# Row 0's degree sums on ScalarE from a second, row-wise copy; row 0's epilogue late in row 1; constant products ahead of the first loads, piecewise first chunks, and an end in four parts

## Chip, cores and metric

The kernel runs on one core of a Trainium2 chip. The metric is device microseconds of one execution. Below, PE is TensorE (PEld its weight loads), ACT is ScalarE, DVE is VectorE, POOL is GpSimd, and SP is the sync engine, whose queue issues most transfers (DMAs).

## What is computed

Two graph layers on 4096 nodes with 256 features; `adj` is a 4096x4096 float32 matrix, used as dense.

```python
h = x @ W0.T + b0
x = layernorm(x + adj @ h)
deg = adj.sum(axis=1)
dis = (deg + 1e-8) ** -0.5
a_norm = dis[:, None] * adj * dis[None, :]
x = layernorm(x + (a_norm @ x) @ W1.T + b1)
```

## The kernel before

The 4096 destination nodes are cut into 8 rows of 512 (`ROWS`, `WIDE`). Both layers run over them, so there are 16 rows of work; the text counts them 0 to 15 (`g` in the code), layer 0 first. Within a row the source nodes come in 8 chunks (`CH`) of 4 blocks of 128 (`JB`). A chunk's adjacency is 128 partitions x 2048 float32 (1 MB), loaded by SP's queue into one of 4 buffers `raw`, in rows of 8 KB.

Products are made in a split form: ScalarE casts `raw` to `adj_hi` (one of 2 slots), VectorE subtracts to get `adj_lo`; features have `feat_hi` and `feat_lo` too. For each chunk TensorE makes 24 products of 512 columns into `gathered`: 8 of `feat_hi` with `adj_hi`, 8 of `feat_lo` with `adj_hi` (then `hi_used` rises and ScalarE may cast the chunk after next into that slot), 8 of `feat_hi` with `adj_lo` (then `chunk_used` rises and VectorE may write the low part of the chunk after next). The order of each engine is written out by hand, with semaphores between engines.

Behind chunk 0 of a row TensorE does the linear step of the row before (`finish`, 24 products of 256 columns into `lin`). It needs `gath_hi` (ScalarE) and `gath_lo` (VectorE) of that row's sums. In layer 0 VectorE also adds up the row's degrees from `raw`: one addition (`add_degrees`) per chunk, the last of them in the next row's chunk 0, followed by two folds (`fold_degrees`), a turn (`turn_degrees`) and a trip through DRAM. A load into `raw` waits for the addition that reads its buffer. The epilogue of the row before is spread over the row: on VectorE half of the sums at chunk 2 and half at chunk 3 (`sum_rows`), `moments` at 4, `scales` at 5; on ScalarE `roots` at 5 and four normalisations (`normalise`) at 6.

Chunks 0 and 1 of row 0 come in eight pieces (`EARLY` = 2). After the last row the linear step runs per half of the features, and each block of 128 nodes is then normalised and stored.

## Time and profile before

| | us |
|---|---|
| median of three runs | 761.22 (760.83 to 761.59) |
| the profiled execution's own time | 761.48 |
| its span | 759.7 |
| TensorE busy | 746.0 (98%) |
| VectorE busy | 557.7 (73%) |
| ScalarE busy | 324.3 (43%) |
| data moved | 143.80 MB, mean 189 GB/s |

The span is what the profile covers; 1.8 us of the execution lie outside it. Busy shares are averages over rows with different loads: VectorE is busy about all the time in layer 0, and about half in layer 1.

### The profile page before, as it was taken

What the parts mean: (1) busy time and instruction counts of PE and PEld (TensorE: products, weight loads), DVE (VectorE), ACT (ScalarE), POOL (GpSimd) and SP (SyncE); (2) the same over time, 40 slices, a digit from 0 to 9 for tenths busy, and PEclk for the clock granted to TensorE, in tenths of its full rate; (3) what the DMA queues carried; (4) which work ended last, traced back from release to release, by engine and by line L of the source; (5) the groups of instructions that cost most, each with busy time, mean ns of one, the idle gap of its engine ahead of it and who ended that gap; (6) DMA issues with size and microseconds to landing.
All of it is one profiled execution on the core that took longest, in us unless ns stands there. A gap on an engine that the chain in (4) does not pass through costs nothing.

```text
span 759.7 us, 9344 instructions
## 1 busy us (share of the span) xinstructions
PE 746.0 (98%) x3456; PEld 624.5 (82%) x3456; DVE 557.7 (73%) x591; ACT 324.3 (43%) x292; POOL 0.2 (0%) x4
## 2 busy tenths in 40 slices
PE   6999999999999999999999999999999999999996
PEld 5788888888888888888888888888888888888885
DVE  6899999888998989999799554735646455554644
ACT  5643634424353343533576344353442434334342
POOL 0000000000000000000000000000000000000000
PEclk9999999999999999999999999999999999999998
DMA  8954545545454464545456545465455645455410
GB/s 301 381 189 174 216 154 204 197 167 198 168 186 167 169 217 167 179 153 203 185 201 243 216 158 208 167 228 187 166 193 188 226 166 194 177 208 201 168 74 28
DMA packets 34084, 143.80 MB, mean 189 GB/s; under 512 B 8337, under 2 KB 16529, under 8 KB 17937
## 3 DMA queue, kind: packets, MB, share of 16 engines
q1 hardware_dynamic: 34064, 143.54, 52.4%
q8 instruction: 13, 0.21, 0.1%
q14 instruction: 7, 0.05, 0.0%
HBM read 139.26 MB, written 4.26 MB: 189 GB/s over the span
## 4 chain that ended last, share of the span: by engine, by line
PE 96%; DMA 1%; SPq 1%; ACT 1%; DVE 0%; issue 0%; DVEq 0%
PE gathered L587 90%; PE lin L616 6%; DMA raw<-adj_t 1%; SPq L210 0%; SPq L209 0%; ACT adj_hi L249 0%; DVE summed L564 0%; ACT done L351 0%; DVE stats L569 0%; PE gathered L616 0%; DVE mean_var L575 0%; ACT root L345 0%; SPq L212 0%; DVE rstd L572 0%; DVEq L563 0%
## 5 line engine op out<-in xcount | busy, mean ns | idle before, releaser
L362 DVE TENSOR_TENSOR adj_lo<-raw,adj_hi 128x2048 fp32r<-128x2048 f32 x126 | 288.3, 2289 | 146.2 <-ACT adj_hi L249 144.8
L249 ACT CAST adj_hi<-raw 128x2048 fp32r<-128x2048 f32 x126 | 241.2, 1914 | 316.0 <-PE gathered L587 290.8
L587 PE MATMUL gathered<-adj_hi,feat_hi 128*128 128x512 f32 x1024 | 256.6, 391 | 7.1 <-ACT adj_hi L297 6.0
L587 PE MATMUL gathered<-adj_hi,feat_lo 128*128 128x512 f32 x1024 | 255.9, 390 | 0.0
L587 PE MATMUL gathered<-adj_lo,feat_hi 128*128 128x512 f32 x1024 | 255.9, 390 | 0.0
L587 PEld LDWEIGHTS gathered<-adj_hi,feat_hi 128*128 128x128 f32 x1024 | 191.8, 189 | 46.7 <-ACT adj_hi L297 6.0
L587 PEld LDWEIGHTS gathered<-adj_lo,feat_hi 128*128 128x128 f32 x1024 | 192.8, 188 | 40.1
L587 PEld LDWEIGHTS gathered<-adj_hi,feat_lo 128*128 128x128 f32 x1024 | 192.8, 188 | 40.1
L375 DVE TENSOR_TENSOR deg_acc<-deg_acc,raw 128x2048 f32<-128x2048 f32 x48 | 109.6, 2283 | 0.0
L256 ACT CAST gath_hi<-gathered 128x1024 fp32r (+1 forms) x15 | 15.3, 1017 | 82.4 <-PE gathered L587 82.4
L410 DVE TENSOR_TENSOR gath_lo<-gathered,gath_hi 128x1024 fp32r<-128x1024 f32 x15 | 18.1, 1209 | 34.3 <-ACT gath_hi L256 34.3
L616 PE MATMUL lin<-w_hi,gath_hi 128*128 128x256 f32 x124 | 35.1, 283 | 0.1
L616 PE MATMUL lin<-w_hi,gath_lo 128*128 128x256 f32 x124 | 35.1, 283 | 0.0
L616 PE MATMUL lin<-w_lo,gath_hi 128*128 128x256 f32 x124 | 35.1, 283 | 0.0
L616 PEld LDWEIGHTS lin<-w_hi,gath_hi 128*128 128x128 f32 x124 | 23.7, 191 | 0.9 <-issue 0.2
L616 PEld LDWEIGHTS lin<-w_lo,gath_hi 128*128 128x128 f32 x124 | 23.7, 191 | 0.6
L616 PEld LDWEIGHTS lin<-w_hi,gath_lo 128*128 128x128 f32 x124 | 23.7, 191 | 0.0
L437 DVE BATCH_NORM_STATS2 stats<-summed 128x6 f32<-128x256 f32 x60 | 22.3, 414 | 0.0
L371 DVE TENSOR_TENSOR deg_acc<-raw 128x2048 f32<-128x2048 f32 x8 | 18.3, 2284 | 0.0
L265 ACT ACTIVATE rows<-summed,shift,rstd 128x256 f32 (+1 forms) x32 | 16.7, 591 | 3.1 <-DVE shift L455 3.1
L423 DVE SCALAR_TENSOR_TENSOR summed<-bias,deg,lin 128x256 f32<-128x256 f32 x32 | 13.9, 475 | 1.4 <-DVE deg L404 1.3
L265 ACT ACTIVATE done<-summed,shift,rstd 128x256 f32<-128x256 f32 x28 | 14.5, 591 | 0.0
(48 smaller groups left out, 157.3 us busy)
## 6 DMA issues: line engine op xcount, KB each, us to landing
raw<-adj_t SPq DMA_DIRECT2D x126, 1024.0 KB, 4.9
out<-done SPq DMA_DIRECT2D x7, 512.0 KB, 3.6
rows<-x SPq DMA_DIRECT2D x6, 512.0 KB, 10.2
raw<-adj_t SPq DMA_DIRECT2D x8, 256.0 KB, 4.7
rows<-x SPq DMA_DIRECT2D x8, 128.0 KB, 4.1
done<-w_t SPq DMA_DIRECT2D x1, 512.0 KB, 12.6
deg_four<-deg_turned SPq DMA_DIRECT2D x32, 2.0 KB, 1.6
out<-done SPq DMA_DIRECT2D x4, 128.0 KB, 1.7
```

Source lines behind the costliest of these rows:

```text
L249: nc.scalar.copy(adj_hi[:, k % SPLIT, :], raw[:, k % RAW, :]).then_inc(hi_ready, 1)
L256: nc.scalar.copy(gath_hi[:, :], gathered[:, g % 2, :]).then_inc(gath_hi_ready, 1)
L265: last = nc.scalar.activation(into, summed[:, b, :], ACT.Identity, bias=shift[:, b:b + 1], scale=rstd[:, b:b + 1])
L362: nc.vector.tensor_tensor(adj_lo[:, k % SPLIT, :], raw[:, k % RAW, :], adj_hi[:, k % SPLIT, :].bitcast(F32), ALU.subtract).then_inc(lo_rea ...
L371: nc.vector.tensor_tensor(deg_acc[:, :], raw[:, 0, :], raw[:, 1, :], ALU.add).then_inc(deg_added, 1)
L375: nc.vector.tensor_tensor(deg_acc[:, :], deg_acc[:, :], raw[:, k % RAW, :], ALU.add).then_inc(deg_added, 1)
L410: nc.vector.tensor_tensor(gath_lo[:, :], gathered[:, g % 2, :], gath_hi[:, :].bitcast(F32), ALU.subtract).then_inc(gath_lo_ready, 1)
L423: nc.vector.scalar_tensor_tensor(summed[:, b, :], bias[:, 0, :], deg[:, b:b + 1], lin[:, b, :], ALU.mult, ALU.add).then_inc(lin_read, 1)
L437: nc.vector.bn_stats(stats[:, b, :], summed[:, b, :]).then_inc(row_stats, 1)
L587: return nc.tensor.matmul(half(gathered, parity, h, WIDE), half(feat, k * JB + j, h, P), half(adjacency, k % SPLIT, j, WIDE), start=start, ...
L616: last = nc.tensor.matmul(into, gath[:, columns], half(w, layer, h, F), start=(h == 0 and gath is gath_hi and w is w_hi), stop=(h == FH - ...
```

## The change

- Start: `x` is laid out so that a load of several blocks has one contiguous run per partition. Block 0 of `x` is loaded by ScalarE's queue and cast by VectorE. Three chunks come in pieces (`EARLY` = 3). TensorE first makes 9 products of constants, which are read by nobody.
- Row 0's degrees: VectorE's additions, folds and turn for row 0 are gone. Row 0 of `adj` is loaded a second time as 16 row-wise strips of 128x1024 (0.5 MB each) by GpSimd's queue, from the landing of chunk 4 (`GATE`) on, into five places (`strip_raw`, `summed`, `deg_acc`), of which three are used again. ScalarE sums each strip along its columns by the accumulator output of a copy: 0 behind chunk 5's cast, 1 and 2 behind 6, 3 to 5 behind 7, then two per chunk in row 1. Loads of row 0 and 1 wait for low splits and no longer for additions of row 0; the weights are loaded behind chunk 7.
- Row 1: the epilogue of row 0 moves to chunks 5 and 6 (sums) and 7 (moments, roots, scales, normalisations).
- End: the last chunk's products, the casts, the splits and the linear step go by quarters of 256 columns; the last block is normalised on VectorE, and the last four stores, before all issued by SP, are issued by SP (blocks 0, 1, 3) and by ScalarE (block 2).

```diff
-EARLY = 2
+EARLY = 3
+GATE = 4
+WARM = 9
...
+        strip_at = [0, 1, 2, 3, 4] + [(d - 5) % 3 for d in range(5, STRIPS)]
...
+                load_piece(0)
+                sp.dma_start(rows[:, 1, :], x[:, 1, :]).then_inc(x_first_loaded[1], 16)
+                load_piece(1)
+                sp.dma_start(rows[:, 2:JB, :], x[:, 2:JB, :]).then_inc(x_loaded[0], 16)
+                load_piece(2)
+                load_piece(3)
+                for k in range(1, CH):
+                    blocks = slice(k * JB, (k + 1) * JB)
+                    sp.dma_start(rows[:, blocks, :], x[:, blocks, :]).then_inc(x_loaded[k], 16)
+                    if k < EARLY:
+                        for q in range(k * JB, (k + 1) * JB):
+                            load_piece(q)
+                        continue
                     if k >= RAW:
-                        sp.wait_ge(deg_added, max(k - RAW, 1))
+                        sp.wait_ge(lo_ready, k - RAW + 1)
                     load_chunk(0, 0, k)
-                    if k == 5:
+                    if k == CH - 1:
                         sp.dma_start(w_raw, w_t.rearrange("l p h o -> p l (h o)")).then_inc(w_loaded, 16)
                         sp.dma_start(bias[:, :, :], biases.partition_broadcast(P)).then_inc(bias_loaded, 16)
-                with sp.Fori(1, ROWS) as g:
+                load_row_layer0(1)
+                with sp.Fori(2, ROWS) as g:
                     load_row_layer0(g)
...
-                def row(g, layer):
-
+                def sum_strips(strips):
+
+                    for d in strips:
+                        act.wait_ge(strip_loaded[d], 16)
+                        nc.scalar.activation(strip(d), strip(d), ACT.Copy,
+                                             accum_out=deg_cols[:, d % QUADS, d // QUADS:d // QUADS + 1]
+                                             ).then_inc(strip_summed, 1)
+
+                def row(g, layer, first=False):
+
+                    at_roots, at_normalise = (7, 7) if first else (5, 6)
                     for k in range(CH):
                         if k == 1:
                             split_gathered(g - 1)
                         split_chunk(g, k)
-                        if k == 5:
+                        if first and k < 5:
+                            sum_strips(range(6 + 2 * k, 8 + 2 * k))
+                        if k == at_roots:
                             roots(g - 1, layer)
-                        if k == 6:
+                        if k == at_normalise:
                             normalise(g - 1, g - 1 - layer * ROWS, layer)
...
+                act.dma_start(rows[:, 0, :], x[:, 0, :]).then_inc(x_first_loaded[0], 16)
...
+                    if k == 5:
+                        sum_strips([0])
                     if k == 6:
-                        act.wait_ge(w_loaded, 16)
-                        split_w(0)
+                        sum_strips([1, 2])
+                act.wait_ge(w_loaded, 16)
+                split_w(0)
+                sum_strips([3, 4, 5])
                 act.wait_ge(constants_ready, 1)
-                row(1, 0)
+                row(1, 0, first=True)
...
+                act.wait_ge(block_done, 3)
+                act.dma_start(out_v[ROWS - 1, :, 2, :], done[:, 2, :]).then_inc(out_stored, 16)
...
+                def row(g, layer, features=False, first=False):
+
+                    degrees = layer == 0 and not first
+                    sums, at_moments, at_scales = ((5, 6), 7, 7) if first else ((2, 3), 4, 5)
                     for k in range(CH):
                         if features:
                             split_features(k)
-                        if k == 4:
+                        if k == at_moments:
                             stats_written(g - 1)
                         split_chunk(g, k)
+                        if k == 0 and degrees and not features:
+                            add_degrees(g - 1, CH - 1)
+                            fold_degrees(g - 1)
+                            turn_degrees(g - 1)
                         if k == 0:
-                            if degrees and not behind:
-                                add_degrees(g - 1, CH - 1)
-                                fold_degrees(g - 1)
-                                turn_degrees(g - 1)
                             split_gathered(g - 1)
-                            if degrees and behind:
-                                add_degrees(g - 1, CH - 1)
-                                fold_degrees(g - 1)
-                                turn_degrees(g - 1)
-                        if k > 0 and degrees and not features:
+                        if k == 0 and features:
+                            add_degrees(g - 1, CH - 1)
+                            fold_degrees(g - 1)
+                            turn_degrees(g - 1)
+                        if first and k == at_moments:
+                            moments(g - 1)
+                        if k > 0 and layer == 0 and not features:
                             add_degrees(g, k - 1)
-                        if k == 2 and degrees:
-                            sum_degrees(g - 1)
-                        if k == 2:
+                        if k == sums[0]:
+                            if layer == 0:
+                                sum_degrees(g - 1)
                             sum_rows(g - 1, g - 1 - layer * ROWS, layer, range(0, IB // 2))
-                        if k == 3:
+                        if k == sums[1]:
                             sum_rows(g - 1, g - 1 - layer * ROWS, layer, range(IB // 2, IB))
-                        if k == 4:
+                        if k == at_moments and not first:
                             moments(g - 1)
-                        if k == 5:
+                        if k == at_scales:
                             scales(g - 1, g - 1 - layer * ROWS, layer)
...
+                nc.vector.memset(gath_lo[:, 0:WIDE].bitcast(F32), 1.0).then_inc(warm_ready, 1)
...
+                dve.wait_ge(x_first_loaded[0], 16)
+                nc.vector.tensor_copy(feat_hi[:, 0, :], rows[:, 0, :]).then_inc(first_feat_ready, 1)
+                dve.wait_ge(first_feat_ready, 1)
...
+                end_moments_of(1)
+                end_shift_of(0)
+                split_part(3)
+                end_rstd_of(1)
+                end_shift_of(1)
+                end_sum(2)
+                end_stats_of(2)
...
+                end_shift_of(3)
+                dve.wait_ge(end_shift, 4)
+                nc.vector.tensor_scalar(done[:, 3, :], summed[:, 3, :], rstd[:, 3:4], shift[:, 3:4],
+                                        ALU.mult, ALU.add).then_inc(last_done, 1)
+
+            @block.gpsimd
+            def _(pool):
+                pool.wait_ge(raw_loaded[GATE % RAW], 16 * (GATE // RAW + (GATE % RAW >= EARLY)))
+                for d in range(STRIPS):
+                    users = [e for e in range(d) if strip_at[e] == strip_at[d]]
+                    if users:
+                        pool.wait_ge(strip_summed, users[-1] + 1)
+                    pool.dma_start(strip(d), adj_first[d]).then_inc(strip_loaded[d], 16)
 
...
+                pe.wait_ge(warm_ready, 1)
+                for _ in range(WARM):
+                    nc.tensor.matmul(lin[:, 0:2, :], gath_lo[:, 0:P], gath_lo[:, 0:WIDE], start=True, stop=True)
+                pe.wait_ge(first_feat_ready, 1)
...
+                product_part(0)
+                product_part(1)
+                pe.wait_ge(part_lo_ready, 1)
+                product_part(2)
                 pe.wait_ge(lin_read, IB * g)
-                for h in range(FH):
-                    pe.wait_ge(half_hi_ready, h + 1)
-                    pe.wait_ge(gath_lo_ready, g + h + 1)
-                    for b in range(IB):
+                pe.wait_ge(part_lo_ready, 2)
+                for b in (0, 1):
+                    for h in range(FH):
                         last = linear_half(b, h, 1, last_lin[b])
-                        if h == FH - 1:
-                            last.then_inc(lin_ready, 1)
+                    last.then_inc(lin_ready, 1)
+                product_part(3)
+                pe.wait_ge(part_lo_ready, 3)
+                for b in (2, 3):
+                    linear_half(b, 0, 1, last_lin[b])
+                pe.wait_ge(part_lo_ready, 4)
+                for b in (2, 3):
+                    linear_half(b, 1, 1, last_lin[b]).then_inc(lin_ready, 1)
...
+    adj_first = np.ascontiguousarray(
+        np.asarray(adj)[:WIDE].reshape(IB, P, QUADS, STRIP).transpose(0, 2, 1, 3)).reshape(STRIPS, P, STRIP)
```

ScalarE's order from row 0's last cast of features to chunk 1 of row 1 (`adj_hi<-raw` is the cast of a chunk, `w_hi` the weight cast, `gath_hi` that of row 0's sums). Before:

```order
L306 CAST feat_hi<-rows 128x1024 [waits x_loaded7]
L249 CAST adj_hi<-raw 128x2048 [waits lo_ready,hi_used,raw_loaded3]
L249 CAST adj_hi<-raw 128x2048 [waits hi_used,lo_ready,raw_loaded0,constants_ready]
L256 CAST gath_hi<-gathered 128x1024 [waits chunk_used]
L249 CAST adj_hi<-raw 128x2048 [waits lo_ready,hi_used,raw_loaded1]
```

The same stretch of the change (`strip_raw`, `summed` and `deg_acc` with `deg_cols` are the sums of strips):

```order
L371 CAST feat_hi<-rows 128x1024 [waits x_loaded7]
L294 CAST adj_hi<-raw 128x2048 [waits lo_ready,hi_used,raw_loaded3]
L346 CAST w_hi<-done 128x512 [waits w_loaded]
L327 ACTIVATE deg_acc,deg_cols<-deg_acc 128x1024 [waits strip_loaded3]
L327 ACTIVATE deg_acc,deg_cols<-deg_acc 128x1024 [waits strip_loaded4]
L327 ACTIVATE strip_raw,deg_cols<-strip_raw 128x1024 [waits strip_loaded5]
L294 CAST adj_hi<-raw 128x2048 [waits hi_used,lo_ready,raw_loaded0,constants_ready]
L327 ACTIVATE strip_raw,deg_cols<-strip_raw 128x1024 [waits strip_loaded6]
L327 ACTIVATE summed,deg_cols<-summed 128x1024 [waits strip_loaded7]
L301 CAST gath_hi<-gathered 128x1024 [waits chunk_used]
L294 CAST adj_hi<-raw 128x2048 [waits lo_ready,hi_used,raw_loaded1]
```

The weight cast and three strips now stand ahead of the cast of row 1's chunk 0, and two strips ahead of `gath_hi`.

ScalarE's order at the end of row 1, from chunk 5's cast to the first cast of the loop over rows from 2 on. Before:

```order
L249 CAST adj_hi<-raw 128x2048 [waits lo_ready,hi_used,raw_loaded1]
L274 ACT_TABLE_LOAD
L274 ACTIVATE root<-deg,eps 128x4 [waits row_moments]
L275 ACTIVATE root<-mean_var,eps 128x4
L249 CAST adj_hi<-raw 128x2048 [waits lo_ready,hi_used,raw_loaded2]
L265 ACTIVATE rows<-summed,shift,rstd 128x256 [waits shift_ready]
L265 ACTIVATE rows<-summed,shift,rstd 128x256 x3
L249 CAST adj_hi<-raw 128x2048 [waits lo_ready,hi_used,raw_loaded3]
L313 UNCONDITIONAL_BRANCH
L313 ISA
L247 ISA [waits raw_loaded0]
L249 CAST adj_hi<-raw 128x2048 [waits lo_ready,hi_used]
```

Of the change, from chunk 7's cast (`raw_loaded3`) on:

```order
L294 CAST adj_hi<-raw 128x2048 [waits lo_ready,hi_used,raw_loaded3]
L319 ACT_TABLE_LOAD
L319 ACTIVATE root<-deg,eps 128x4 [waits row_moments]
L320 ACTIVATE root<-mean_var,eps 128x4
L310 ACTIVATE rows<-summed,shift,rstd 128x256 [waits shift_ready]
L310 ACTIVATE rows<-summed,shift,rstd 128x256 x3
L382 UNCONDITIONAL_BRANCH
L382 ISA
L292 ISA [waits raw_loaded0]
L294 CAST adj_hi<-raw 128x2048 [waits lo_ready,hi_used]
```

The roots and normalisations have moved behind the row's last cast, directly ahead of the cast of row 2's chunk 0.

VectorE's order in the change, from the second half of the sums at chunk 6 to the scales:

```order
L510 SCALAR_TENSOR_TENSOR summed<-bias,deg,lin 128x256 [waits lin_ready] x2
L520 TENSOR_TENSOR summed<-summed,rows 128x256 [waits lin_read] x2
L524 BN_STATS stats<-summed 128x6 [waits row_summed] x2
L445 TENSOR_TENSOR adj_lo<-raw,adj_hi 128x2048 [waits chunk_used,hi_ready,row_stats]
L533 BN_AGGR mean_var<-stats 128x2 x4
L460 TENSOR_TENSOR deg_acc<-deg_acc,raw 128x2048 [waits deg_added]
L539 RECIPROCAL dis<-root 128x4 [waits root_ready]
L540 RECIPROCAL rstd<-root 128x4
L542 SCALAR_TENSOR_TENSOR shift<-mean_var,rstd 128x4 [waits rstd_ready]
```

Behind them stands, as in every row of this loop before, the string at the start of row 2:

```order
L444 REGISTER_ALU [waits hi_ready]
L445 TENSOR_TENSOR adj_lo<-raw,adj_hi 128x2048 [waits chunk_used]
L459 ISA
L460 TENSOR_TENSOR deg_acc<-deg_acc,raw 128x2048 [waits deg_added]
L465 ISA
L466 TENSOR_TENSOR deg_acc<-deg_acc 128x1024 [waits deg_added]
L471 TENSOR_TENSOR deg_part<-deg_acc 128x512 [waits deg_quad_ready,deg_folded]
L478 TENSOR_REDUCE deg_quad<-deg_part 128x4x4 [waits deg_ready,deg_part_ready]
L497 ISA [waits gath_hi_ready]
L497 TENSOR_TENSOR gath_lo<-gathered,gath_hi 128x1024
```

Its first split waits for ScalarE's cast of row 2's chunk 0, and the split of row 1's sums (`gath_lo`) comes last in it; only what precedes the string has moved.

## Rows read from the trace of the kernel before

**Rows 1.** The page: span, and TensorE's busy time, share and instructions.
```profile
span 759.7 us, 9344 instructions
PE 746.0 (98%) x3456; PEld 624.5 (82%) x3456; DVE 557.7 (73%) x591; ACT 324.3 (43%) x292; POOL 0.2 (0%) x4
```

**Rows 2.** Chain that ended last: start us, duration us, what.
```profile
20.74 38.37 PE gathered L587 x168
59.11 2.87 PE lin L616 x24
61.98 43.55 PE gathered L587 x192
...
105.53 2.87 PE lin L616 x24
```

**Rows 3.** Timeline of row 0: start, duration, engine, line, instruction [idle before].
```profile
0.74 0.39 SPq L209 DMA_DIRECT2D rows<-x  x1
...
1.20 0.42 SPq L210 DMA_DIRECT2D raw<-adj_t  x1
...
5.06 0.41 ACT L296 CAST feat_hi<-rows 128x256 fp32r<-128x256 f32 x1 [3.04 <-DMA raw<-adj_t]
5.37 0.61 ACT L297 CAST adj_hi<-raw 128x512 fp32r<-128x512 f32 x1
...
6.03 1.22 PE L587 MATMUL gathered<-adj_hi,feat_hi 128*128 128x512 f32 x2 [6.03 <-ACT adj_hi L297]
...
10.46 1.05 PE L587 MATMUL gathered<-adj_lo,feat_hi 128*128 128x512 f32 x2
...
12.28 0.62 PE L587 MATMUL gathered<-adj_lo,feat_hi 128*128 128x512 f32 x2
...
22.81 1.92 ACT L249 CAST adj_hi<-raw 128x2048 fp32r<-128x2048 f32 x1 [1.18 <-DMA raw<-adj_t]
```

**Rows 4.** Busy time by stretch; at the end granted clock, DMA share, GB/s.
```profile
0.00:20.00 20.00, 13.66 (x48) 10.73 (x48) 11.65 (x20) 10.96 (x19) 0.20 (x4) 1.00 0.89 306
20.00:38.00 18.00, 17.26 (x76) 14.31 (x77) 16.67 (x9) 11.45 (x9) 0.00 (x0) 1.00 1.02 380
...
142.50:144.50 2.00, 2.00 (x10) 1.69 (x9) 2.00 (x2) 0.00 (x0) 0.00 (x0) 1.00 1.00 422
```

**Rows 5.** Timeline of VectorE in row 1, chunks 2 to 5.
```profile
67.41 0.18 DVE L404 TENSOR_REDUCE deg<-deg_four 128x4 f32<-128x16 f32 x1
...
69.75 2.27 DVE L362 TENSOR_TENSOR adj_lo<-raw,adj_hi 128x2048 fp32r<-128x2048 f32 x1
...
76.37 2.29 DVE L362 TENSOR_TENSOR adj_lo<-raw,adj_hi 128x2048 fp32r<-128x2048 f32 x1
...
80.78 0.37 DVE L446 BATCH_NORM_AGGREGATE mean_var<-stats 128x2 f32<-128x6 f32 x4
...
85.45 0.17 DVE L452 RECIPROCAL dis<-root 128x4 f32<-128x4 f32 x1
```

**Rows 6.** Timeline of ScalarE in row 1: chunk 4's cast, normalisations, chunk 6's cast.
```profile
72.55 1.92 ACT L249 CAST adj_hi<-raw 128x2048 fp32r<-128x2048 f32 x1 [4.91 <-DMA raw<-adj_t]
...
85.92 2.08 ACT L265 ACTIVATE rows<-summed,shift,rstd 128x256 f32<-128x256 f32 x4 [1.96 <-DVE shift L455]
87.90 1.90 ACT L249 CAST adj_hi<-raw 128x2048 fp32r<-128x2048 f32 x1
```

**Rows 7.** Timeline of VectorE around the start of row 2.
```profile
94.93 2.29 DVE L362 TENSOR_TENSOR adj_lo<-raw,adj_hi 128x2048 fp32r<-128x2048 f32 x1 [0.24 <-ACT adj_hi L249]
...
102.08 1.19 DVE L410 TENSOR_TENSOR gath_lo<-gathered,gath_hi 128x1024 fp32r<-128x1024 f32 x1
103.20 2.29 DVE L362 TENSOR_TENSOR adj_lo<-raw,adj_hi 128x2048 fp32r<-128x2048 f32 x1
```

**Rows 8.** Timeline of the end: last chunk's first product of the halves, last normalisations.
```profile
744.37 0.39 PE L587 MATMUL gathered<-adj_hi,feat_lo 128*128 128x512 f32 x1
...
756.45 1.12 ACT L351 ACTIVATE done<-summed,shift,rstd 128x256 f32<-128x256 f32 x2
```

More of the change, by code:

```diff
@@ L113, in graph_layers @@
         feat_lo_ready = sem("feat_lo_ready")
+        warm_ready = sem("warm_ready")
+        first_feat_ready = sem("first_feat_ready")
         piece_hi_ready = sem("piece_hi_ready")
@@ L122, in graph_layers @@
         constants_ready = sem("constants_ready")
+        strip_loaded = [sem(f"strip_loaded{d}") for d in range(STRIPS)]
+        strip_summed = sem("strip_summed")
         deg_added = sem("deg_added")
@@ L337, in _, with split_part @@
                 act.wait_ge(lin_ready, IB * g)
-                for h in range(FH):
-                    act.wait_ge(half_summed, h + 1)
-                    nc.scalar.copy(gath_hi[:, h * WIDE:(h + 1) * WIDE],
-                                   half(gathered, g % 2, h, WIDE)).then_inc(half_hi_ready, 1)
-                for b in range(IB + 1):
-                    if b < IB:
-                        act.wait_ge(row_moments, IB * g + b + 1)
-                        nc.scalar.activation(root[:, 0, b:b + 1], mean_var[:, b, 1:2], ACT.Sqrt,
-                                             bias=eps[:, 0:1]).then_inc(root_ready, 1)
-                    if b == 0:
-                        act.wait_ge(out_stored, 16 * (ROWS - 1))
-                    else:
-                        act.wait_ge(shift_ready, g + b)
-                        nc.scalar.activation(done[:, b - 1, :], summed[:, b - 1, :], ACT.Identity,
-                                             bias=shift[:, b - 1:b], scale=rstd[:, b - 1:b]
-                                             ).then_inc(block_done, 1)
+                def split_part(q):
+                    act.wait_ge(part_summed, q + 1)
+                    nc.scalar.copy(gath_hi[:, part(*parts[q])],
+                                   gathered[:, g % 2, part(*parts[q])]).then_inc(part_hi_ready, 1)
@@ new lines, in end_root_of, with end_normalise @@
+                def end_root_of(b):
+                    act.wait_ge(end_moments, b + 1)
+                    nc.scalar.activation(root[:, 0, b:b + 1], mean_var[:, b, 1:2], ACT.Sqrt,
+                                         bias=eps[:, 0:1]).then_inc(end_root, 1)
+                def end_normalise(b):
+                    act.wait_ge(end_shift, b + 1)
+                    nc.scalar.activation(done[:, b, :], summed[:, b, :], ACT.Identity,
+                                         bias=shift[:, b:b + 1], scale=rstd[:, b:b + 1]).then_inc(block_done, 1)
@@ L536, in _ @@
                 dve.wait_ge(bias_loaded, 16)
-                row(1, 0)
+                row(1, 0, first=True)
                 with dve.Fori(2, ROWS) as g:
@@ new lines, in end_sum, with end_stats_of @@
+                def end_sum(b):
+                    dve.wait_ge(lin_ready, IB * g + b + 1)
+                    nc.vector.scalar_tensor_tensor(
+                        summed[:, b, :], last_lin[b], dis[:, N // P - IB + b:N // P - IB + b + 1],
+                        rows[:, N // P - IB + b, :], ALU.mult, ALU.add).then_inc(end_summed, 1)
+                def end_stats_of(b):
+                    dve.wait_ge(end_summed, b + 1)
+                    nc.vector.bn_stats(stats[:, b, :], summed[:, b, :]).then_inc(end_stats, 1)
```

210 lines of the change are left out of this document (130 added, 80 removed).

## The prediction

> **What bounds the kernel now.** I read the page first: TensorE (PE) is busy 746.0 of the 759.7 us of the span, 98% [rows 1]. The chain of work that ended last says when it isn't [rows 2]. From 20.74 on it is TensorE without a break. The 192 products of a row take 43.55 us and the linear step of the row before 2.87, so a row takes 46.42 and sixteen take 742.7. The chain's first TensorE piece (168 products, ending at 59.11) includes chunk 0 of row 1, 24 products or 5.44 us; row 0's products therefore end at 53.67. They need 43.55, so the start loses 10.1. The end takes the other 6.9 (759.7 - 742.7 - 10.1). Only these 17.0 us can be won. Everything else is cover, and can only be lost.
>
> The timeline of the start splits the 10.1 [rows 3]. The first products start at 6.03, after the first adjacency piece (issued second, at 1.20) has landed and two casts have followed, from 5.06 and 5.37. A pair of products then starts every 0.85 us, each taking twice the 0.227 of later: that is 1.2 GHz for 512 columns, although the granted clock of this stretch reads 1.00 [rows 4]. From near 10.9 on it is 0.227, the 2.4 GHz level. The 48 products of chunks 0 and 1 take 13.66 us [rows 4], 2.8 more than at full pace, and end at 19.69. Then TensorE waits 1.05 for chunk 2's cast, until 20.74, and that cast waited for its data.
>
> The windows show why [rows 4]: the DMA engines are busy to a share of 0.89 in the first 20 us and 1.02 up to 38; they moved 306 and 380 GB/s. In a stretch that moves only adjacency, in rows of 8 KB, they reach 422. Row 0 is thus close to its data as well as to TensorE.
>
> In row 1 I read VectorE (DVE) and ScalarE (ACT) beside the chain [rows 5, 6]. VectorE does a low split and a degree addition per chunk of 5.44, 4.4 together (76.37 to 80.78). With half of the sums of the row before it needs 6.6 or more, so it falls behind for two chunks and recovers in the next ones. Before, those are chunks 2 and 3, with four light chunks behind them.
>
> **The start.** The adjacency piece is now issued first, 0.46 earlier. Its feature cast (5.06 to 5.37, 0.31) leaves ScalarE's path. So the first products start near 5.3. Nine constant products of 0.43 (3.8 us) start once a memset is done, near 1.4, and end near 5.3: about where the data comes. The lower pace lasted 4.9 us before; if it lasts as long again, it ends near 6.4, and costs row 0 about 0.6 in place of 2.2. Chunk 2 in pieces takes away the 1.05. Row 0 could then end at 5.3 + 43.55 + 0.6 = 49.4; chunk 3, cast in one piece, adds about 0.5 (before, it was cast at 22.81 and ready at 24.73; TensorE will now want it at 22.2; the loads that no longer wait for degree additions, and wider rows of x, bring it about 2 earlier). That makes 49.9 if nothing else takes bandwidth: a gain of 3.8.
>
> **The strips.** But ScalarE now sums row 0 from a second copy of it, 16 strips of 0.52 MB. Six are summed ahead of the cast of row 1's chunk 0 (the order of ScalarE, above), and so is the weight cast. What has to land before that cast: x 4.2 MB, row 0 8.4, weights and bias 0.8, chunk 0 of row 1 1.0, six strips 3.1, together 17.6 MB. The first 20 us moved 6.1. The other 11.5 take 27.3 at 422 GB/s: 47.3. A transfer in a full queue ends late: chunk 3's (6.3 MB by then) was cast at 22.81, when 7.2 MB had been moved, so add 0.9 MB or 2.1 us. With the cast (1.9) row 1 can start at 51.3; at 380 GB/s at 54.5. I take 52.0, nearer the first, since rows of x are now 4 KB and not 1 KB: 1.7 gained, ends 3.8 gained and 0.8 lost. The Trainium skill, "DMA: Bandwidth & Descriptors", *Issuing engines are not separate DMA queues*, says that transfers of all engines run on the same 16 DMA engines; the share of 1.02 agrees, and by this rule GpSimd's queue brings no bandwidth. The same page's *Specifications* put HBM at about 358 GB/s for a core; by it row 1 would start near 56, but 422 was measured here, so the sum goes by the rows.
>
> A strip's sum costs ScalarE about what a cast of 1024 columns does, 1.05; ScalarE is busy 43% of the span [rows 1] and idled 4.9 ahead of chunk 4's cast [rows 6], so sixteen are hidden if their data is there. That VectorE loses row 0's additions is worth nothing by itself: TensorE never waited for it after 20.74.
>
> **The late epilogue in row 1.** Let 0 be the start of row 1's chunk 1 (61.98 before); chunk k starts at 5.44 (k - 1), row 2 at 38.1. Before, the load of chunk 4 waited for the first addition (67.41 or +5.4), and its cast followed 5.1 later, at 72.55 [rows 6]. Now two strips may be on the way beside it: at half the bandwidth 1 MB takes 2.5 longer. I take 6.4 and an addition that ends at +5.6: cast at 12.0 to 13.9. Low split and addition of chunk 4 then end at 18.4. Chunk 5 with the first half of the sums takes 6.75 (2.2 + 2.2 + 2.34), chunk 6 with the second 6.6 (69.75 to 76.37): 31.8 [rows 5]. Chunk 7's split 34.0, moments 34.3, addition 36.5, scales and the way to ScalarE 0.47: 37.0. Now ScalarE: the four normalisations take 1.98 (85.92 to 87.90), and behind them is queued the cast of row 2's chunk 0, 1.92: 40.9. TensorE wants it at 38.1. **It waits 2.8.** If chunk 4 came in time, chunk 5's split would start at 16.4 and the wait would be 0.9; with a whole 2.5 and strips that hold up ScalarE it is about 4.5.
>
> Then comes the second wait. VectorE can't split row 2's chunk 0 before that cast, and its order puts the last degree addition, two folds and the turn ahead of the low split of the gathered sums. Before, this string ran from 94.93 to 103.20, 8.3 us, and started 5.2 ahead of row 2 (105.53 - 5.44 = 100.09); the linear step began at 105.53 [rows 7, 2]. Now it starts with row 2's first product. TensorE's chunk 0 covers 5.44 of 8.3: **it waits 2.9 more** ahead of the linear step. Behind that, rows 2 to 15 keep their order and their slack.
>
> **The end.** Before, it is 13.2 us from the last chunk's product at 744.37 to the end of the last normalisation (756.45 + 1.12), and the last store and its issue follow (2.1 to the span's end) [rows 8]. In quarters: 36 products of 256 columns and 12 of the linear step at 0.12 end at 5.7; the last quarter's products at 7.2; its cast and split (0.4 each) at 8.3; blocks 2 and 3 of the linear step at 8.7 and 9.0. Behind it VectorE has, for two blocks, sum, statistics, moments, reciprocal and shift, about 3.1 with two trips to ScalarE, and the last block's normalisation: near 12.2. Gain 1.0, ends 0.5 and 1.6.
>
> **Sum.** -1.7 + 2.8 + 2.9 - 1.0 = +3.0 on the profiled 759.7: 762.7. That run took 761.48, so 1.8 lies outside the span: 764.5. It was 0.26 above the median of the runs, 761.22: **764.2**.
>
> **Rivals.** *A, the strips are hidden*, chunk 4 is in time: row 0 ends at 49.9, the waits are 0.9 and 2.9: -3.8 + 3.8 - 1.0 = -1.0, 760.2. For it: measured peaks of 422; against: 17.6 MB by then. *B, faster*: the late epilogue costs nothing, because the shift is there before +31; then the cast, and the string behind it, run under chunk 7. It leaves -2.7, 758.5, or with A's start 756.4. It is decided by when chunk 5's low split starts: at or before +12.5. Against it: that split needs the slot which chunk 3's products free at +16.3. *C, bandwidth decides*: 380 GB/s, or GpSimd's queue takes more than its half, so row 1 starts at 54.5 (0.8 lost), the first wait is 4.5: +0.8 + 4.5 + 2.9 - 1.0 = +7.2, 768.4. For it: ScalarE takes strips in order, so one late strip holds casts. *The constants don't raise the clock*: this costs 1.6 at the start, and little of it at row 1's start, which the data sets.
>
> **Numbers.** Forecast 0.44 (own range 762.0 to 766.5), A 0.22, B 0.14, C 0.20. Below A's 760.2 lies a little, above C's 768.4 a little: 759.5 to 769.0. A measurement of this kernel can tell 0.2%, 1.5 us. Faster: B and a seventh of A, 0.17. Within: the rest of A and 0.03 of the forecast, 0.22. Slower: 0.61.
>
> **What would show it.** First real products near 5.3 and at the full pace near 6.4; row 0's last product near 52, with ScalarE waiting for transfers in chunks 6 and 7 and ahead of row 1; row 1's chunk 4 cast late; one TensorE wait of 1 to 4 at row 2's first product, released by ScalarE's cast behind the normalisations, and one of 2.9 ahead of row 1's linear step, released by VectorE; nothing from there to the end; last product to end of normalising 1.0 shorter. I am wrong if those two waits are missing, or if strips cost row 0 nothing or over 5.

## The result and the profile after

The changed kernel takes **768.31 us** (median of 4 runs, 767.08 to 769.75), the kernel before 761.4 beside it: a ratio of 1.0089 [1.0077, 1.0101], 6.8 us slower. The forecast was 764.2 (759.5 to 769.0). The profiled execution of the changed kernel took 769.75, the longest of its four; its span is 768.0, 8.3 above that of before [rows 1]. The page of the changed kernel:

```profile
span 768.0 us, 9437 instructions
PE 753.7 (98%) x3489; PEld 629.6 (82%) x3489; DVE 542.9 (71%) x592; ACT 341.7 (44%) x330; POOL 8.8 (1%) x20
```

TensorE is busy 7.7 longer, with only 33 more instructions. Some 4.1 of that are the nine unread products, made in time that was idle before; the rest says that products took longer somewhere. VectorE is busy 14.8 less. The chain that ended last (start, duration, what) says where, up to the place from which both kernels run alike:

```profile
49.99 2.00 issue
51.99 1.91 ACT adj_hi L294
53.94 8.55 PE gathered L720 x24
62.50 2.87 PE lin L749 x24
65.37 16.59 PE gathered L720 x74
...
102.58 1.81 ACT adj_hi L294
104.73 2.00 issue
106.73 2.30 DVE deg_acc L460
109.05 1.24 DVE deg_acc L466
110.31 0.70 DVE deg_part L471
111.69 1.17 DVE gath_lo L497
113.00 4.23 PE lin L749 x24
117.23 43.99 PE gathered L720 x192
161.22 2.87 PE lin L749 x24
```

The timeline of TensorE has the waits, in brackets:

```profile
1.47 4.11 PE L781 MATMUL lin<-gath_lo 128*128 128x512 f32 x9 [1.47 <-DVE gath_lo L589]
5.72 0.70 PE L720 MATMUL gathered<-adj_hi,feat_hi 128*128 128x512 f32 x2
...
9.22 0.73 PE L720 MATMUL gathered<-adj_hi,feat_hi 128*128 128x512 f32 x2 [0.52 <-ACT adj_hi L362]
...
48.89 1.98 PE L720 MATMUL gathered<-adj_lo,feat_hi 128*128 128x512 f32 x8
53.94 3.78 PE L720 MATMUL gathered<-adj_hi,feat_hi 128*128 128x512 f32 x8 [3.08 <-ACT adj_hi L294]
...
104.43 2.14 PE L720 MATMUL gathered<-adj_hi,feat_hi 128*128 128x512 f32 x8 [0.96 <-ACT adj_hi L294]
...
113.00 0.35 PE L749 MATMUL lin<-w_hi,gath_hi 128*128 128x256 f32 x1 [2.79 <-DVE gath_lo L497]
```

Against before [rows 2, 3]: the real products start 0.3 earlier and at the full pace. Row 0's end near 50.7 (48.89 and eight products of 0.227) instead of 53.67, 3.0 better. Then TensorE waits 3.2 (the bracket, 3.08, counts from the drawn end of the last product), so row 1 starts 0.27 later than before. Its chunk 0 takes 8.55 where 5.44 were usual, +3.1. Row 2's first product waits 0.95, the linear step another 3.1 (113.00 less 104.43 and 5.44). Then that step takes 4.23 instead of 2.87, and the row behind it 43.99 instead of 43.55: +1.8. From 161.22 on all pieces are those of before, and the end is 1.0 shorter. 0.27 + 3.1 + 0.95 + 3.1 + 1.8 - 1.0 = 8.2 of the 8.3: 4.9 of slow products, and waits.

The windows of the changed kernel (busy time by engine, then granted clock, DMA share, GB/s) explain the slow products:

```profile
45.00:50.00 5.00, 5.00 (x23) 4.13 (x22) 2.45 (x2) 3.76 (x7) 0.00 (x0) 1.00 1.02 419
50.00:55.00 5.00, 1.92 (x7) 1.24 (x6) 1.02 (x1) 3.01 (x4) 0.53 (x1) 0.81 1.03 423
55.00:60.00 5.00, 5.00 (x13) 3.94 (x12) 3.78 (x3) 4.84 (x6) 1.06 (x2) 0.51 1.01 410
60.00:65.00 5.00, 5.00 (x34) 4.54 (x33) 1.01 (x1) 2.44 (x3) 1.06 (x2) 1.00 0.55 188
...
115.00:120.00 5.00, 5.00 (x22) 4.42 (x22) 4.77 (x5) 0.00 (x0) 0.00 (x0) 0.70 0.06 2
```

Behind the wait of 3.2 the granted clock is 0.51 from 55 to 60, the 1.2 GHz level, and 13 products are made there where 23 were made from 45 to 50. PE reads as busy in both. The same column shows the DMA engines full, at 408 to 423 GB/s in every stretch of 5 from 20 to 60. GpSimd's queue added no bandwidth. By the Trainium skill, "DMA: Bandwidth & Descriptors", *Issuing engines are not separate DMA queues*, transfers run on the same 16 DMA engines whichever engine issues them. The trace agrees: 408 to 423 with both queues, 420 from 20 to 25 with SP's alone (GpSimd issues its first strip at 25.41), and 422 before [rows 4].

ScalarE around row 1, changed kernel:

```profile
46.24 0.62 ACT L346 CAST w_hi<-done 128x512 fp32r<-128x512 f32 x1 [1.81 <-DMA done<-w_t]
...
49.81 0.18 ACT L327 ACTIVATION_READ_ACCUMULATOR strip_raw<-strip_raw 128x1 f32 x1
51.99 1.90 ACT L294 CAST adj_hi<-raw 128x2048 fp32r<-128x2048 f32 x1 [2.00 <-issue]
...
75.24 1.92 ACT L294 CAST adj_hi<-raw 128x2048 fp32r<-128x2048 f32 x1 [2.13 <-DMA raw<-adj_t]
...
100.50 2.09 ACT L310 ACTIVATE rows<-summed,shift,rstd 128x256 f32<-128x256 f32 x4 [2.04 <-DVE shift L542]
102.49 1.89 ACT L294 CAST adj_hi<-raw 128x2048 fp32r<-128x2048 f32 x1
```

ScalarE is done with strip 5 at 49.99 and stands idle for 2.0. The load of row 1's chunk 0, issued at 29.41, took 22.5, to 51.91, and its cast begins at 51.99. So it is the data of chunk 0 itself that TensorE waits for at row 1's start, and not ScalarE's work on the strips.

The last two rows are the queueing that the prediction described: row 2's chunk 0 is cast behind the four normalisations. The chunk 4 cast (75.24) comes 27.25 ahead of it; this distance returns in the experiments.

### The profile page after: what moved, and what is told of

It reads as the page before. It is cut to its first block, busy times and chain, and to the rows that moved or that the text cites. A ratio compares the mean times of both kernels' runs of the same rounds, so it can differ in the third digit from the quotient of the medians.

```text
span 768.0 us, 9437 instructions
## 1 busy us (share of the span) xinstructions
PE 753.7 (98%) x3489; PEld 629.6 (82%) x3489; DVE 542.9 (71%) x592; ACT 341.7 (44%) x330; POOL 8.8 (1%) x20
## 3 DMA queue, kind: packets, MB, share of 16 engines
q1 hardware_dynamic: 30608, 143.26, 51.4%
## 4 chain that ended last, share of the span: by engine, by line
PE 88%; DMA 5%; DVE 4%; ACT 1%; issue 1%; SPq 0%; DVEq 0%; ACTq 0%
PE gathered L720 81%; PE lin L749 6%; DMA raw<-adj_t 5%; DVE deg_acc L460 1%; DVE adj_lo L445 1%; PE gathered L822 1%; ACT adj_hi L294 1%; DVE summed L510 0%; ACT rows L310 0%; DVE summed L520 0%; DVE deg_acc L466 0%; DVE adj_lo L606 0%; DVE gath_lo L497 0%; ACT strip_raw L327 0%; ACT deg_acc L327 0%
## 5 line engine op out<-in xcount | busy, mean ns | idle before, releaser
L720 PE MATMUL gathered<-adj_lo,feat_hi 128*128 128x512 f32 x1016 | 252.6, 389 | 0.0
L720 PEld LDWEIGHTS gathered<-adj_lo,feat_hi 128*128 128x128 f32 x1016 | 190.5, 188 | 40.1 <-DVE adj_lo L606 0.6
L460 DVE TENSOR_TENSOR deg_acc<-deg_acc,raw 128x2048 f32<-128x2048 f32 x42 | 96.0, 2285 | 0.0
L524 DVE BATCH_NORM_STATS2 stats<-summed 128x6 f32<-128x256 f32 x60 | 22.5, 418 | 0.0
L456 DVE TENSOR_TENSOR deg_acc<-raw 128x2048 f32<-128x2048 f32 x7 | 16.0, 2285 | 0.0
```

Of the source, the lines that this page charges most:

```text
L456: nc.vector.tensor_tensor(deg_acc[:, :], raw[:, 0, :], raw[:, 1, :], ALU.add).then_inc(deg_added, 1)
L460: nc.vector.tensor_tensor(deg_acc[:, :], deg_acc[:, :], raw[:, k % RAW, :], ALU.add).then_inc(deg_added, 1)
L524: nc.vector.bn_stats(stats[:, b, :], summed[:, b, :]).then_inc(row_stats, 1)
L720: return nc.tensor.matmul(half(gathered, parity, h, WIDE), half(feat, k * JB + j, h, P), half(adjacency, k % SPLIT, j, WIDE), start=start, ...
```

## The experiments

Each is one edit. Ratios are against the kernel before, run beside it; the timelines are those of one execution of each kernel.

**1. The late epilogue alone** (kernel before, nothing else changed):

```diff
-                def row(g, layer, features=False):
+                def row(g, layer, features=False, first=False):
+                    sums, at_moments, at_scales = ((5, 6), 7, 7) if first else ((2, 3), 4, 5)
...
+                    at_roots, at_normalise = (7, 7) if first else (5, 6)
...
-                row(1, 0)
+                row(1, 0, first=True)
```

> The kernel before with one thing of the change: row 0's epilogue in row 1 at chunks 5, 6 and 7. If the two waits at row 2 come from the place of the epilogue alone, TensorE waits about 0.9 at row 2's first product and 2.9 to 3.1 ahead of row 1's linear step; where the clock falls behind the second wait as it did in the change (4.2 us for the linear step in place of 2.9, and 0.4 more in the next row), 1.8 are added: 765.2 to 767.0 against 761.4. The rival, that they come from the strips and the late chunk 4, gives 761.4 and no wait there.

766.49 us, ratio 1.0068 [1.0047, 1.0089]: **+5.2**. Its timeline, TensorE then ScalarE:

```profile
101.48 2.11 PE L591 MATMUL gathered<-adj_hi,feat_hi 128*128 128x512 f32 x8 [1.27 <-ACT adj_hi L249]
...
110.05 0.35 PE L620 MATMUL lin<-w_hi,gath_hi 128*128 128x256 f32 x1 [2.84 <-DVE gath_lo L411]
...
72.69 1.91 ACT L249 CAST adj_hi<-raw 128x2048 fp32r<-128x2048 f32 x1 [4.94 <-DMA raw<-adj_t]
...
99.54 1.89 ACT L249 CAST adj_hi<-raw 128x2048 fp32r<-128x2048 f32 x1
```

Both forecast waits are there, without a strip in the program. The span grew by 4.8: row 2's first product starts at 101.48 for 100.09 [rows 2], 1.4, and 3.4 are lost ahead of the linear step and in it. So the two waits come from the epilogue's place in row 1.

**2. Row 1's gathered sums split ahead of the additions** (changed kernel, row 2 peeled on VectorE):

```diff
-                with dve.Fori(2, ROWS) as g:
+                row(2, 0, behind=True)
+                with dve.Fori(3, ROWS) as g:
```

> The changed kernel, with VectorE's low split of row 1's gathered sums put ahead of the last addition, the folds and the turn, in row 2 alone. If the second wait is the string on VectorE, it goes, with the slow stretch behind it: 3.1 + 1.8 less, 763.4; the wait of 0.9 at row 2's first product stays. The rival, that the linear step waits for ScalarE's cast of the sums behind the normalisations, leaves 768.3.

768.01 us, ratio 1.0082 [1.0066, 1.0099]: not the 763.4 that was expected, but the time that the rival named. Its reason is not what happened, though: the wait ahead of row 1's linear step is gone (2.8 in the changed kernel, none here), so that wait was VectorE's string, as supposed. But the wait in front of it, at row 2's first product, grew from 0.96 to 4.60, and the clock fell behind it:

```profile
52.58 2.11 PE L721 MATMUL gathered<-adj_hi,feat_hi 128*128 128x512 f32 x8 [1.52 <-ACT adj_hi L294]
...
106.59 3.78 PE L721 MATMUL gathered<-adj_hi,feat_hi 128*128 128x512 f32 x8 [4.60 <-ACT adj_hi L294]
...
77.83 1.90 ACT L294 CAST adj_hi<-raw 128x2048 fp32r<-128x2048 f32 x1 [6.76 <-DMA raw<-adj_t]
...
104.65 1.88 ACT L294 CAST adj_hi<-raw 128x2048 fp32r<-128x2048 f32 x1
```

In this execution row 1 started 1.4 earlier than in the changed kernel and kept its pace. Yet row 2's first cast came at 104.65 instead of 102.49. Chunk 4's data was later (77.83), and from its cast to row 2's first cast it is 26.8 us again.

**3. The wait at row 1's start filled** with 14 products that nobody reads:

```diff
+                for _ in range(14):
+                    nc.tensor.matmul(lin[:, 0:2, :], feat_hi[:, 0, 0:P], feat_hi[:, 0:2, :].rearrange("p b f -> p (b f)"), start=True, stop=True)
                 row(1, 1, 0)
```

> The changed kernel with 14 more products that nobody reads (3.2 us at full pace) between row 0 and row 1, in the place of TensorE's wait. If the slow pace in row 1's chunk 0 (8.6 us in place of 5.4) comes from the idling ahead of it, chunk 0 takes 5.4 and starts where it did, 53.9: 3.1 less, 765.2. The rival, that the pace falls for another reason, leaves 768.3. In both, the wait itself is only filled.

767.95 us, ratio 1.0086 [1.0069, 1.0103]. The clock held: the filling runs from 50.22, row 1's products start at 53.39, and 16 of them take 3.6 instead of 6.6.

```profile
50.22 3.34 PE L799 MATMUL lin<-feat_hi 128*128 128x512 f32 x14
53.39 1.98 PE L720 MATMUL gathered<-adj_hi,feat_hi 128*128 128x512 f32 x8
55.20 1.98 PE L720 MATMUL gathered<-adj_hi,feat_lo 128*128 128x512 f32 x8
...
103.95 3.41 PE L720 MATMUL gathered<-adj_hi,feat_hi 128*128 128x512 f32 x8 [3.98 <-ACT adj_hi L294]
```

So an idle TensorE causes the slow chunk, as supposed. But the median stayed, at the rival's 768.3 and not at the 765.2 that was expected: row 2's first product, in place of 104.43, starts at 103.95, behind a wait of 4.0 and at the low clock. Of the 3.5 by which TensorE was earlier at row 1's chunk 1 (61.86 for 65.37), 0.5 is left. (The span of this execution, 765.9, is 2.1 shorter than the 768.0 shown above. The other 1.6 are clock: it held in row 1's linear step, which took 3.1 instead of 4.2, and behind it.) The distance from chunk 4's cast to row 2's first cast is nearly the same in every kernel with the late epilogue in which chunk 4 waits for its data:

| kernel | chunk 4's cast | row 2's first cast | between |
|---|---|---|---|
| late epilogue alone | 72.69 | 99.54 | 26.9 |
| changed kernel | 75.24 | 102.49 | 27.2 |
| row 1's wait filled | 74.58 | 102.02 | 27.4 |
| gathered sums first | 77.83 | 104.65 | 26.8 |
| strips whole, sums small (experiment 5) | 74.41 | 101.25 | 26.8 |

Row 2's start hangs on chunk 4's data in row 1, through VectorE (low splits, additions, both halves of the sums, moments, scales) and the normalisations, and not on TensorE. (With the small strips of experiment 4, chunk 4 is cast at 67.95, in time. There the string starts from chunk 5's cast, at 73.39, and the distance from that one is 22.45, as in the changed kernel: 80.04 to 102.49.) Once VectorE sets the pace, time that TensorE loses between the two casts is free, and time that it saves is worth nothing.

**4. The strips made small**, and **5. loaded whole but summed small**. Both leave out 960 of a strip's 1024 columns in row 0's degrees. Experiment 4 has both edits below, experiment 5 the first alone.

```diff
-                        nc.scalar.activation(strip(d), strip(d), ACT.Copy,
+                        nc.scalar.activation(strip(d)[:, 0:64], strip(d)[:, 0:64], ACT.Copy,
...
-                    pool.dma_start(strip(d), adj_first[d]).then_inc(strip_loaded[d], 16)
+                    pool.dma_start(strip(d)[:, 0:64], adj_first[d, :, 0:64]).then_inc(strip_loaded[d], 16)
```

> The changed kernel with strips of 64 columns in place of 1024 in load and sum (row 0's degrees are then sums over a sixteenth of the columns); the order and the waits stay. If the strips' bandwidth and work are what row 1 waits for, row 1 starts at 50.7 without a wait and at full pace: 3.2 + 3.1 less, 762.0, with both waits at row 2 as before (0.9 and 3.1). The rival, that row 1 waits for the later weight load or the order of ScalarE, leaves 768.3.

762.91 us, ratio 1.0022 [1.0013, 1.0032]. Expected were 762.0, and no wait at row 1's start.

> The changed kernel with the strips loaded whole, but only 64 columns of each summed (row 0's degrees are then sums over a sixteenth of the columns): ScalarE's work of the sums is gone and the bandwidth stays. If the bandwidth is what row 1's start waits for, the cast of its chunk 0 still starts at 51 to 52 and TensorE waits 2 to 3 for it; chunk 4 may come a little earlier. If it is ScalarE's work, row 1 starts without a wait at 50.7.

767.44 us, ratio 1.0087 [1.0071, 1.0104]: as slow as the changed kernel. Row 1's and row 2's first products, first with small strips, then loaded whole (TensorE's timeline):

```profile
50.30 1.98 PE L720 MATMUL gathered<-adj_hi,feat_hi 128*128 128x512 f32 x8
...
97.78 2.12 PE L720 MATMUL gathered<-adj_hi,feat_hi 128*128 128x512 f32 x8 [0.89 <-ACT adj_hi L294]
...
106.34 0.35 PE L749 MATMUL lin<-w_hi,gath_hi 128*128 128x256 f32 x1 [2.83 <-DVE gath_lo L497]
```

```profile
52.72 3.45 PE L720 MATMUL gathered<-adj_hi,feat_hi 128*128 128x512 f32 x8 [2.46 <-ACT adj_hi L294]
...
103.19 3.61 PE L720 MATMUL gathered<-adj_hi,feat_hi 128*128 128x512 f32 x8 [2.41 <-ACT adj_hi L294]
```

The strips cost 768.3 - 762.9 = 5.4 us (5.1 by the ratios), and it is their bytes, 7.9 of 8.4 MB left out, that cost it: with the bytes kept and most of ScalarE's work gone, 0.9 comes back by the medians and 0.2 by the ratios, which these runs can't tell from nothing. With small strips the waits are 0, 0.9 and 2.8, rival A's within 0.1.

**6. The epilogue one chunk earlier** (changed kernel; sums at chunks 4 and 5, moments, roots and scales at 6):

```diff
-                    at_roots, at_normalise = (7, 7) if first else (5, 6)
+                    at_roots, at_normalise = (6, 7) if first else (5, 6)
...
-                    sums, at_moments, at_scales = ((5, 6), 7, 7) if first else ((2, 3), 4, 5)
+                    sums, at_moments, at_scales = ((4, 5), 6, 6) if first else ((2, 3), 4, 5)
```

> The changed kernel with row 0's epilogue one chunk earlier in row 1: sums at chunks 4 and 5, moments, roots and scales at 6, normalisations behind chunk 7's cast. If the chain on VectorE from chunk 4's late data to the normalisations decides row 2's start, it now ends 5 us sooner: no wait at row 2's first product, the linear step waits under 1, and the pace doesn't fall there: 5 less, 763.3. The rival, that what is saved turns into a wait for the last strips at chunk 4, leaves over 766.

764.65 us, ratio 1.0046 [1.0028, 1.0065]: 3.7 better than the changed kernel, for 5 expected. ScalarE's timeline, then TensorE's:

```profile
95.47 2.08 ACT L310 ACTIVATE rows<-summed,shift,rstd 128x256 f32<-128x256 f32 x4 [0.25 <-DVE shift L542]
97.45 1.90 ACT L294 CAST adj_hi<-raw 128x2048 fp32r<-128x2048 f32 x1
...
100.87 1.98 PE L720 MATMUL gathered<-adj_hi,feat_hi 128*128 128x512 f32 x8
```

The wait at row 2's first product is gone: its cast starts at 97.45 and TensorE wants it at 100.87. Waits of 0.8 and 0.5 late in the row and of 1.8 ahead of the linear step (expected was under 1) are left. The profile shows a wait of only 1.3 at row 1's start and no fall of the clock, so part of the 3.7 may be owed to that. Its four runs fall into two pairs, 763.3 and 765.9, and the profile is one of the first pair.

**7 to 11. The start and the end without strips and without the late epilogue.** The kernel before gets the end in four parts, or the start, or both; VectorE keeps row 0's degrees, and the epilogue its place. Of the end and of the start:

```diff
-        half_summed = sem("half_summed")
+        part_summed = sem("part_summed")
...
+                split_part(0)
+                split_part(1)
+                split_part(2)
+                act.wait_ge(out_stored, 16 * (ROWS - 1))
+                end_root_of(0)
+                split_part(3)
```

```diff
-EARLY = 2
+EARLY = 3
+WARM = 9
...
+                pe.wait_ge(warm_ready, 1)
+                for _ in range(WARM):
+                    nc.tensor.matmul(lin[:, 0:2, :], gath_lo[:, 0:P], gath_lo[:, 0:WIDE], start=True, stop=True)
```

> The kernel before with the end in four parts alone: from the last chunk's first product to the end of the last normalisation 12.2 in place of 13.2: 1.0 less, 760.2. The rival, that the smaller products and the longer chain on VectorE eat it, gives 761.2.

759.96 us, ratio 0.9981 [0.9972, 0.9990], as expected.

> The kernel before with only the start of the change (constant products, adjacency piece ahead of x, chunk 2 in pieces, x in wide rows); the degrees stay with VectorE, the epilogues and the end as before. Start and end together gained 3.2 us and the end alone 1.6. If the gains add: start alone gains 1.6 to 2.4, 759.2 to 760.0 us; row 1's first product starts at 51.2 to 51.5 in place of 53.7. Rival: the start's gain is lost again at row 1's first product or at row 2's when the end is as before, 761 us, with a TensorE wait there of over 1 us.

759.44 us, ratio 0.9973 [0.9963, 0.9982], inside the expected 759.2 to 760.0, though row 1's first product starts at 51.9, later than the 51.2 to 51.5 expected.

> The start (other layout of x, first loads, three chunks in pieces, constant products) and the end in four parts of the change, on the kernel before: row 0's degrees stay with VectorE and its epilogue in chunks 2 to 6 of row 1. If strips and late epilogue are all that costs, row 0 ends near 50.7 as in the change, there is no wait after it, and the end is 1.0 shorter: 4.0 less than before, 757.2. The rival, that VectorE with the additions can't keep up with an earlier row 0, gives back up to 3 at the end of row 0: 760.

758.35 us, ratio 0.9958 [0.9944, 0.9971]. The two parts are worth 1.4 and 2.1, together 3.2. Expected were 4.0 (757.2), with row 0's end near 50.7; row 1 starts at 51.4, so the rival, that VectorE's additions give a part back, is partly true. Two edits of this kernel looked at what limits its start:

```diff
-WARM = 9
+WARM = 0
```

> Start and end of the change on the kernel before, without the nine constant products. Theory: the constants bring the lower pace (0.427 us for 512 columns) forward to a time when no data is there; without them the first real products run at it for about 4.9 us, which costs 11 or 12 products 0.2 us each, 2.2 us, of which the waits of 0.6 for data in row 0 give back up to 1.3: 759.3 to 760.5 us. Rival: data sets the end of row 0 anyway, 758.4 us as with them (within 0.4).

758.92 us, ratio 0.9970 [0.9959, 0.9981]: below the 759.3 to 760.5 expected, and just above the rival's 758.4.

```diff
+                    if q == 2 * JB - 1:
+                        add_degrees(0, 1)
...
-                add_degrees(0, 1)
                 split_x(EARLY)
```

> Start and end of the change on the kernel before, with VectorE's first degree addition right behind chunk 1's low pieces instead of behind chunk 2's: the load of chunk 4 waits for that addition, so it is issued some 5 us earlier. Theory: the waits of about 0.6 in the second half of row 0 come from chunk 4's load; they go, row 1 starts at 50.7 in place of 51.3, 757.8 us. Rival 1: the addition of 2.2 delays the low pieces of chunk 2, and TensorE waits there instead: 758.4 to 760. Rival 2: the DMA engines are full already, and the order of issue changes nothing: 758.4.

**757.71 us**, ratio 0.9954 [0.9941, 0.9968], the shortest of all, for 757.8 expected. From the chain of each: start and end together, then without the constants, then with the addition earlier.

```profile
24.87 2.29 DVE deg_acc L429
27.18 11.05 DMA raw<-adj_t
38.25 1.92 ACT adj_hi L280
40.22 16.62 PE gathered L679 x72
```

```profile
5.99 51.46 PE gathered L679 x216
```

```profile
18.16 38.07 PE gathered L680 x166
```

With the constants, TensorE waits at 40.22 for a load that was issued behind an addition of VectorE (24.87 to 27.16). From its first real product to row 1's first (40.22 + 16.62 - 5.44 = 51.4, from 5.89) row 0 takes 45.5, 2.0 over its 43.55. Without the constants row 0 and chunk 0 of row 1 (216 products, 49.0 at the full pace) take 51.46 in one piece: 2.5 lost to the low clock, and not one wait. So the constants save 2.5, of which 2.0 are waited away. By medians they are worth 0.6, which these runs can't tell from nothing (the ratios' intervals overlap). With the first addition earlier, row 1 starts at 18.16 + 38.07 - 5.44 = 50.8. That gain of 0.6 is as small, but span (756.4 to 755.8) and row 1's start say the same.

## Why the prediction was right, and where it missed

The direction was right, and both waits that were forecast for row 2 are there, released by what was said; from 161.22 on nothing changed but the end. The time is inside the stated range, but outside the forecast's own (762.0 to 766.5): it lies in the stated one only because that took in the rivals A and C. Rival C's 768.4 is within 0.1 of what was measured, and that is luck, as its terms were not the measured ones (below).

The size was low by 4.1 in the medians and by 5.3 in the profiled spans (768.0 for 762.7). Term by term, in the profile: row 1 starts 0.27 later and not 1.7 earlier (+2.0), the clock adds 4.9 where the sum has nothing, the first wait at row 2 is 0.95 for 2.8 (-1.9), and the second 3.1 for 2.9 (+0.2).

- **First real products near 5.3, full pace near 6.4.** They started at 5.72, at the full pace at once (0.227 apart). The term of 0.6 for a low pace was not needed, nor the 0.5 for chunk 3, which kept nobody waiting. In their place 1.4 went in short waits for pieces, all before 14.4 and the longest at 9.22. Row 0 ended at 50.7, and near 50.4 with small strips, for 49.9.
- **The strips, row 1 at 52.0.** The term was mis-sized: row 1 started at 53.94, so of the gain of 1.7 nothing came. The kind of sum was right: 17.6 MB have to land. The addend was too small. I took 0.9 MB for what else would be on the way; by 51.9 the trace has moved 19.59 MB, 2.0 more. With 2.0 in place of 0.9 MB the sum gives 53.9. Chunk 0's load took 22.5, with the loads of chunks 1 to 3 and strips sharing the engines. Experiments 4 and 5 are the proof: without the bytes the wait isn't there, and with the bytes and little work it is. The place was wrong, too. I expected row 0's last product near 52 and named as a sign of being wrong that strips cost row 0 nothing. Taken by the letter, that sign is there: row 0 ended at 50.7, and between 50.1 and 50.9 in the other kernels with whole strips. The whole delay stands in one piece at row 1's start, and behind it the clock fell.
- **The clock: the term that is missing.** I let a wait cost its own length. Behind 3.2 of idle TensorE went back to 1.2 GHz and lost 3.1 more, and behind the pair of waits in row 2 another 1.8: 4.9 of the 8.3. I had named the clock at the start, where it was known, and forgot it where new waits arise. Experiment 3 shows the cause of the first: with TensorE kept at work, the chunk took its 5.44. The 4.9 are those of the profiled execution, the longest of four. Its mean granted clock was 0.992, that of the others 0.994 to 0.996, and 0.997 to 0.999 in the kernel before. Taken against 0.998, the missing part of the span is 4.6 us in the profiled one and, by the same estimate, 1.5 to 3 in the others.
- **The late epilogue, +2.8 and +2.9.** Alone it costs 5.2 (experiment 1), by 1.4 and 3.4; 0.9 and 2.9 were forecast for it without strips, 2.8 and 2.9 with them. In the changed kernel the waits were 0.95 and 3.1. The first is short because TensorE itself was 5.1 late for chunk 1 of row 1 (65.37, for 60.3 in the forecast), while VectorE's string runs from chunk 4's data. It isn't a cost avoided but one paid earlier, as experiment 3 shows: with row 1 on time at full pace, that wait is 4.0.
- **The end, -1.0.** 1.0 in the spans, 1.4 by the runs of experiment 7. This term was right.
- **The rivals.** A is what experiment 4 runs: its waits came out within 0.1. Its span is 759.7, for the 758.7 of A: row 1 started at 50.4 for 49.9, and 0.2 more went in the linear step. (Its median of 762.9 is 1.3 above its profiled execution, 761.6.) B is refuted: the epilogue alone costs 5.2. C had the size (768.4), and half of its reason: row 1 at 54.5, for 53.94. But its 380 GB/s was wrong (408 to 423), and it had 4.5 for a first wait that was 0.95, and nothing for the clock, which took 4.9 in the profile. Waits near 4.5 were seen in experiments 2 and 3 (4.6 and 4.0).

By the ratios the parts nearly add up: start and end -3.2, late epilogue +5.2, the strips' bytes +5.1 (1.0089 less 1.0022) make +7.1, for 6.8 measured. What VectorE's relief in row 0 is worth, which the prediction put at nothing, can be read from row 1's start: 51.4 with start and end alone, where loads wait for additions, and 50.5 with small strips, where they don't, so about 0.9 (one profile of each). Experiment 11 gets 0.6 of it by issuing one addition earlier.

**Left open.** Why the clock fell behind some waits and not behind others. Waits of 1.3, 1.5 and 1.6 at a first product left it alone, those of 2.4 and more at a row's first product did not. But behind 2.84 and 2.83 ahead of the linear step (experiments 1 and 4) it held, the step taking 3.1 for 2.87, while 2.79 at the same place of the changed kernel cost 1.8. The Trainium skill, "TensorE: Matmul & The Clock Gate", *Part 1: The HAM clock gate*, says that the gate's decision does not start with the kernel, and that the point of change differs from run to run. The spread of the changed kernel's runs, 767.08 to 769.75, and of their mean granted clocks would fit. So would experiment 1's: 0.998 in the profiled execution, where the clock held, and 0.995 to 0.997 in the others. One profile of each kernel can't show it. How much of the 3.7 of experiment 6 is the clock's is open as well.

## What to carry to other kernels

Price an added stream in bytes that must land before the consumer's first instruction, and count the loads queued behind it too: on a stretch where the DMA engines are full, a second copy of the data delays everyone, whichever queue issues it. An engine at 73% is by itself no reason to move work off it (here worth about 0.9, against 5.1 for the bytes); find first which wait ends last. A new wait on TensorE may cost its length twice (here 3.2 of wait and 3.1 of clock); but before filling it, see whether the next wait hangs on TensorE at all.

## What the runs showed of the hardware

- A wait of 2.4 to 4.6 us at a row's first product was followed by 1.2 GHz for 1.5 to 3.1 us of extra time, with PE shown as busy (granted clock 0.50 and 0.51 in two kernels). Waits of 1.3, 1.5 and 1.6 had no such effect.
- Behind nine unread products, made from 1.47 on, the first real ones started 0.227 apart; in experiment 10, without them, they started at 5.99 and were 0.43 to 0.5 apart until 10.4.
- The 16 DMA engines carried 408 to 423 GB/s for 35 us with two queues; one queue alone had 420 just before, and 422 in the kernel before. The 358 that the prediction gave is, by the Trainium skill, "HBM Reference", *Specifications (TRN2)*, the share when both cores of a domain stream, and the page has a core alone at about 425; the trace agrees with that. A 1 MB load issued into that took 17.6 in the median and 22.5 for row 1's chunk 0; with small strips the median was 12.6.
- A sum of a strip on ScalarE took 1.06, as a cast of the same size does, and 0.19 for the read of the accumulator (two sums in a row start 1.05 apart); on 64 columns it took 0.25 and 0.19.
